# Cross-attention block after the MLP: the turned output moved to the bank of the exponentials, its low part to GpSimd, value copies to ScalarE, and the MLP's residual adds re-placed

**Profiler page.** How to read it: one execution, slowest core, us unless ns; L and a number is a source line. 1 busy time by engine, 2 the same in 40 slices (tenths; PEclk the granted TensorE clock), 3 DMA queues, 4 the chain that set the end, 5 groups by cost and what they waited for, 6 DMA issues and landing times.

```text
span 1475.1 us, 27504 instructions
## 1 busy us (share of the span) xinstructions
PE 1411.4 (96%) x11643; PEld 1248.0 (85%) x11643; DVE 895.8 (61%) x1929; ACT 612.0 (41%) x993; POOL 317.1 (21%) x310
## 2 busy tenths in 40 slices
PE   4999999999999999999999999999899898997998
PEld 3899999999998889999999999888897667686797
DVE  6566757666666676766666666676345656566332
ACT  4534343343333663334333434365224443436431
POOL 4201101101011111110101101124763321133364
PEclk7999999999999999999999999999999987987899
DMA  5000000000000000000000000101010000000001
GB/s 174 30 30 2 29 2 29 29 2 29 30 1 30 2 30 2 29 30 1 30 29 1 30 30 1 34 1 33 1 33 1 30 2 1 1 1 2 1 16 42
DMA packets 29008, 30.59 MB, mean 21 GB/s; under 512 B 652, under 2 KB 28884, under 8 KB 28884
## 3 DMA queue, kind: packets, MB, share of 16 engines
q1 hardware_dynamic: 28660, 28.72, 6.1%
q10 hardware_dynamic: 226, 0.10, 0.0%
HBM read 26.73 MB, written 2.10 MB: 20 GB/s over the span
## 4 chain that ended last, share of the span: by engine, by line
PE 91%; DVE 6%; ACT 1%; issue 1%; DMA 1%; POOL 0%; SPq 0%; DVEq 0%; ACTq 0%
PE pair_q L196 12%; PE pair_q L197 12%; PE pair_q L198 12%; PE pair_c L787 8%; PE pair_c L196 6%; PE pair_c L197 5%; PE pair_c L198 5%; PE pair_l L758 5%; PE pair_k L196 4%; PE pair_k L198 4%; PE pair_k L197 4%; PE pair_l L957 2%; PE pair_l L941 2%; PE pair_k L923 2%; PE pair_c L804 1%; DVE EXP L1376 1%
## 5 line engine op out<-in xcount | busy, mean ns | idle before, releaser
L591 POOL TENSOR_TENSOR WLO<-W,WHI 128x512 fp32r<-128x512 f32 x68 | 85.6, 1291 | 754.4 <-DVE WHI L1254 754.4
L1187 DVE STREAM_TRANSPOSE PRT<-PR 32x256 f32<-32x256 f32 x512 | 223.3, 436 | 8.4
L1039 ACT ACTIVATE QT<-pair_q,PB 128x512 f32<-128x512 f32 x128 | 87.9, 687 | 195.6 <-PE pair_q L198 195.6
L1195 DVE TENSOR_TENSOR CLO<-pair_c,CHI 128x512 fp32r<-128x512 f32 x128 | 87.8, 690 | 131.8 <-ACT CHI L1032 131.7
L196 PE MATMUL pair_c<-WHI,CHI 128*128 128x256 f32 x512 | 153.7, 300 | 0.8 <-DVE CLO L1195 0.8
L196 PE MATMUL pair_q<-WHI,C_HI 128*128 128x256 f32 x512 | 149.5, 292 | 0.0
L197 PE MATMUL pair_q<-WLO,C_HI 128*128 128x256 f32 x512 | 144.6, 282 | 0.0
L197 PE MATMUL pair_c<-WLO,CHI 128*128 128x256 f32 x512 | 144.5, 282 | 0.0
L198 PE MATMUL pair_q<-WHI,C_LO 128*128 128x256 f32 x512 | 144.5, 282 | 0.0
L198 PE MATMUL pair_c<-WHI,CLO 128*128 128x256 f32 x512 | 144.3, 282 | 0.0
L1202 DVE TENSOR_TENSOR X<-X,pair_c 128x512 f32<-128x512 f32 x128 | 88.0, 687 | 83.6 <-PE pair_c L198 82.9
(11 more groups left out here) (237 smaller groups left out, 3319.5 us busy)
## 6 DMA issues: line engine op xcount, KB each, us to landing
W<-in_wall SPq DMA_DIRECT2D x18, 1024.0 KB, 5.5
V<-in_ctx SPq DMA_DIRECT2D x4, 512.0 KB, 5.5
X<-in_x SPq DMA_DIRECT2D x4, 512.0 KB, 6.5
XN<-in_w SPq DMA_DIRECT2D x2, 1024.0 KB, 5.4
out<-X SPq DMA_DIRECT2D x4, 512.0 KB, 3.0
wraw<-in_qw SPq DMA_DIRECT2D x1, 256.0 KB, 3.0
wraw<-in_kw SPq DMA_DIRECT2D x1, 256.0 KB, 4.0
wraw<-in_vw SPq DMA_DIRECT2D x1, 256.0 KB, 4.4
```

The source lines that it names most:

```text
L591: i = e.tensor_tensor(dst[:, j, :, :], W[a][:, j, :, :], hi[:, j, :, :].bitcast(F32), ALU.subtract)
L1039: e.activation(QT[:, h, :], PROJ[h], ACT.Identity, bias=PB[a][:, 0, h:h + 1]).then_inc(q_out, 1)
L1187: i = e.transpose(PRT[b * S + z:b * S + z + 32, :, b * S + y:b * S + y + 32], PR[b * S + y:b * S + y + 32, :, z:z + 32])
L1195: e.tensor_tensor(CLO[:, h, :], CB2[h], CHI[:, h, :].bitcast(F32), ALU.subtract).then_inc(c_lo, 1)
```

**Starting point.**

| | before |
|---|---|
| median time | 1477.31 us (3 runs, 1474.48 to 1477.33) |
| time of the profiled execution | 1476.83 us |
| span of the profiled execution | 1475.1 us |
| mean granted clock of TensorE | 0.964 |
| busy: TensorE | 1411.4 us (96%) |
| busy: VectorE, ScalarE, GpSimd | 895.8, 612.0, 317.1 us |

**Reference program.**

```python
def second_block(x, latents, attention_mask, ...):      # x = context, latents = result of the first block
    residual = latents
    h = concatenate([x, latents], axis=1)
    q = (latents @ q_w + q_b).reshape(b, k_len, NH, DH)
    kv = (h @ kv_w + kv_b).reshape(b, p + k_len, NH, DH, 2)
    kmat, v = kv[..., 0], kv[..., 1]
    attn = einsum('bkhd,bnhd->bhkn', q, kmat) / DH
    attn = where(full_mask[:, None, None, :], attn, -inf)
    attn = softmax(attn)
    attn_out = einsum('bhkn,bnhd->bkhd', attn, v).reshape(b, k_len, H)
    attn_out = attn_out @ out_w + out_b + residual
    out = rmsnorm(attn_out, postnorm_w)
    out = gelu(out @ mlp_w1 + mlp_b1) @ mlp_w2 + mlp_b2
    return out + residual
```

**Modification.**

- OUTS is now the first 128 columns of TURNED's bank. `turn_out` waits for this step's copy of the turned exponentials (`tl_out`), and the next `turn_exps` waits until ScalarE has taken OUTS out (`ao_full`). `weighted` no longer waits for `ao_lo`.
- ScalarE copies OUTS twice: the high part, and then in full into the new SBUF buffer AOF. GpSimd makes the low part from AOF, four steps later; VectorE no longer does.
- The copies of the projected values out of PSUM (`values_out`) go from VectorE to ScalarE. The four value projections of group 0 move from ahead of the loop into its steps 0 and 1.
- The steps that carry the next group's latents, projections and values move: TURN_AT 0 to 2, and the others by one or two steps; the same for the output products, squares and norms of the last group.
- In the first block's MLP the residual add of group 0 moves from tile 19 to 12 (the second from 21 to 20), the bias adds from tiles 18, 20, 22, 26 to 5, 15, 20, 24, and `owh` from tile 12 to 11.

```diff
-        TURNED, SUMS, OUTS = LB2[0], LB2[1][:, 0:JP * VW], LB2[1][:, P:2 * P]
+        TURNED, OUTS, SUMS = LB2[0], LB2[0][:, 0:P], LB2[1][:, 0:JP * VW]
+        AOF = [at(f"AOF{a}", 29.75 + a / 2, [P, DC, S]) for a in range(2)]
...
-            e.tensor_copy(dst[HALF[0], 2 * u:2 * u + 2, :, 0:DH], part[HALF[0], :, :, :])
-            e.tensor_copy(dst[HALF[1], 2 * u + 1, :, 0:DH], part[HALF[1], 0, :, :])
-            e.tensor_copy(dst[HALF[1], 2 * u, :, 0:DH], part[HALF[1], 1, :, :]).then_inc(vl_out, 1)
-        TURN_AT, PROJECT_AT, VALUES_AT = 0, {2: 0, 3: 1, 5: 2, 6: 3, 8: 4, 9: 5}, {10: 0, 12: 1, 13: 2, 14: 3}
+            e.activation(dst[HALF[0], 2 * u:2 * u + 2, :, 0:DH], part[HALF[0], :, :, :], ACT.Copy)
+            e.activation(dst[HALF[1], 2 * u + 1, :, 0:DH], part[HALF[1], 0, :, :], ACT.Copy)
+            e.activation(dst[HALF[1], 2 * u, :, 0:DH], part[HALF[1], 1, :, :], ACT.Copy).then_inc(vl_out, 1)
+        TURN_AT, PROJECT_AT, VALUES_AT = 2, {3: 0, 4: 1, 6: 2, 7: 3, 9: 4, 10: 5}, {11: 0, 12: 1, 14: 2, 15: 3}
...
-        OUT_AT = {D3: 0, D3 + 1: 1, D3 + 2: 2, D3 + 3: 3, D3 + 5: 4, D3 + 6: 5}
-        ROOT_AT, NORM_AT = D3 + 8, {D3 + 9: 0, D3 + 10: 1, D3 + 11: 2}
-        SQUARE_AT = {D3 + 3: 0, D3 + 5: 1, D3 + 8: 2}
+        OUT_AT = {D3: 0, D3 + 1: 1, D3 + 2: 2, D3 + 4: 3, D3 + 6: 4, D3 + 7: 5}
+        ROOT_AT, NORM_AT = D3 + 9, {D3 + 10: 0, D3 + 11: 1, D3 + 12: 2}
+        SQUARE_AT = {D3 + 3: 0, D3 + 6: 1, D3 + 9: 2}
...
             @block.gpsimd
-                    if q in (18, 20, 22, 26):
-                        bias2(e, mlp0, (18, 20, 22, 26).index(q))
+                    if q in (5, 15, 20, 24):
+                        bias2(e, mlp0, (5, 15, 20, 24).index(q))
...
+                def context_lo(b):
+                    e.wait_ge(ao_hi, b + 1)
+                    e.wait_ge(ao_full, b + 1)
+                    toks = slice(b * S, (b + 1) * S)
+                    e.tensor_tensor(H_LO[:, :, toks], AOF[b % 2][:, :, :], H_HI[:, :, toks].bitcast(F32),
+                                    ALU.subtract).then_inc(ao_lo, 1)
                 for s in range(STEPS):
                     masked_queries(s)
+                    if s >= 9 and s % 2 == 1:
+                        context_lo((s - 9) // 2)
...
+                for b in range((STEPS - 8) // 2, B):
+                    context_lo(b)
                 out_base(e, G - 1)
...
             @block.tensor
                 for i in range(6):
                     project(e, 0, i)
-                for u in range(4):
-                    project_v(e, 0, u)
...
                 def turn_exps(s):
                     e.wait_ge(expl_done, s + 1)
                     if s >= 1:
                         e.wait_ge(tl_out, s)
+                    if s >= 4:
+                        e.wait_ge(ao_full, (s - 2) // 2)
...
                 def weighted(s):
-                    if s >= 2:
-                        e.wait_ge(ao_lo, s // 2)
...
                 def turn_out(b):
                     e.wait_ge(an_done, 2 * b + 2)
+                    e.wait_ge(tl_out, min(2 * b + 4, STEPS))
+                    if b >= 1:
+                        e.wait_ge(ao_full, b)
                     e.transpose(OUTS, AN[b % 2][:, :, :, :].rearrange("p m j d -> p (m j d)"),
                                 ident[:, :]).then_inc(at_done, 1)
...
+                    if s < 2:
+                        project_v(e, 0, 2 * s)
+                        project_v(e, 0, 2 * s + 1)
...
             @block.scalar
-                        e.activation(H_HI[:, :, b * S:(b + 1) * S], OUTS.rearrange("p (h k) -> p h k", h=2),
-                                     ACT.Copy).then_inc(ao_hi, 1)
+                        part = OUTS.rearrange("p (h k) -> p h k", h=2)
+                        e.activation(H_HI[:, :, b * S:(b + 1) * S], part, ACT.Copy).then_inc(ao_hi, 1)
+                        if b >= 2:
+                            e.wait_ge(ao_lo, b - 1)
+                        e.activation(AOF[b % 2][:, :, :], part, ACT.Copy).then_inc(ao_full, 1)
...
+                        if i in VALUES_AT:
+                            values_out(e, g, VALUES_AT[i])
+                    if s < 2:
+                        values_out(e, 0, 2 * s)
+                        values_out(e, 0, 2 * s + 1)
...
             @block.vector
-                    if q in (19, 21, 28):
-                        add(e, mlp0, (19, 21, 28).index(q))
+                    if q in (12, 20, 28):
+                        add(e, mlp0, (12, 20, 28).index(q))
...
-                    if s >= 5 and s % 2 == 1:
-                        b = (s - 5) // 2
-                        e.wait_ge(ao_hi, b + 1)
-                        toks = slice(b * S, (b + 1) * S)
-                        e.tensor_tensor(H_LO[:, :, toks], OUTS.rearrange("p (h k) -> p h k", h=2),
-                                        H_HI[:, :, toks].bitcast(F32), ALU.subtract).then_inc(ao_lo, 1)
...
-                        if i in VALUES_AT:
-                            values_out(e, g, VALUES_AT[i])
```

More of the change, by code:

```diff
@@ L292, in program @@
         al_done, rl_done, an_done = sem("al_done"), sem("rl_done"), sem("an_done")
-        at_done, ao_hi, ao_lo = sem("at_done"), sem("ao_hi"), sem("ao_lo")
+        at_done, ao_hi, ao_full, ao_lo = sem("at_done"), sem("ao_hi"), sem("ao_full"), sem("ao_lo")
         m_in, m_hi, m_split = sem("m_in"), sem("m_hi"), sem("m_split")
@@ L681, in _ @@
                         out_base(e, (s - D3 + 1) // 2)
-                    if s == D3 + 12:
+                    if s == D3 + 13:
                         norm_lo(e, norm1, 0, 0)
-                    if s == D3 + 13:
+                    if s == D3 + 14:
                         norm_lo(e, norm1, 0, 1)
-                    if s == D3 + 14:
+                    if s == D3 + 15:
                         norm_lo(e, norm1, 0, 2)
+                for b in range((STEPS - 8) // 2, B):
+                    context_lo(b)
                 out_base(e, G - 1)
@@ L1011, in _ @@
                     out_product(e, v, KB2)
-                e.wait_ge(tl_out, STEPS)
                 down(e, mlp1, 0)
@@ L1119, in _ @@
                     project_out(e, 0, i)
+                e.wait_ge(v_one, 2)
                 e.wait_ge(eps_set, 1)
@@ L1326, in _ @@
                         e.tensor_copy(wh[:, :, :, :], wraw[:, :, :, :]).then_inc(wh_done, 1)
-                    if q == 12:
+                    if q == 11:
                         e.wait_ge(ow_in, 16)
@@ L1347, in _ @@
                 add(e, mlp0, G - 1)
[L1348 to L1351, removed]
                 for s in range(STEPS + 4):
@@ L1394, in _ @@
                     if s in NORM_AT:
-                        if s == D3 + 9:
+                        if NORM_AT[s] == 0:
                             e.wait_ge(m_split, 2)
```

**Forecast.** TensorE, busy 96% of the span, was taken as the bound; 4 + 2 (MLP) + 15 (net waits) + 3 (pipeline start) + 4 (clock) = 28 us, so 1449 us, range 1434 to 1467 us.

**After the run.** Run time went down by 2.5%.

The changed kernel takes 1440.44 us (median; 1436.07 to 1440.84) against 1477.05 us of the kernel before measured with it: ratio 0.9751, 95% interval 0.9726 to 0.9776, or 36.6 us less. The profiled execution has a span of 1438.7 us against 1475.1 us.

What follows compares the result with a forecast made beforehand.

Steps and rivals of the forecast that it cites:

- The weighted sums' wait for the low part goes away: Attention loop: the 22.9 us wait for VectorE's low part, in 16 of 32 odd steps, goes away entirely.
- What comes back: Attention loop: the output's transpose waiting for the exponentials' copy, and ScalarE's second copy, cost 8 us in about ten light steps.
- The clock: Attention loop: fewer pauses hold TensorE's clock up for longer; only 4 us counted, as the last light steps keep pauses.
- The gain in idle time: Attention loop: the weighted sums' 22.9 us wait removed, less 8 us of new waits, net 15 us.
- The pipeline's start, 3 us: Start of the attention loop: group 0's value projections, moved into steps 0 and 1, fill the pipeline's start, 3 us.
- The MLP, 6 us: First MLP: a 4.0 us wait before a `down` matmul goes with the earlier residual add, plus about 2 us of clock.
- The other side: Attention loop: ScalarE waits of about 1 us in all 32 odd steps return 30 us, about 1479 us; slower, chance 0.05.

**Why the prediction was right, and which of its terms were not.**

The prediction was 1449 us in a range of 1434 to 1467 us, faster with chance 0.90; measured were 1440.44 us, 36.6 us less than before where 28 us were forecast.

**The main cause.** In the attention block TensorE paused, mostly for 1.3 to 1.5 us, in 16 of the 32 odd steps, because the weighted sums and the finished output shared a PSUM bank, and VectorE's low part of that output had to be subtracted out of it first. TensorE's clock was at 1.2 GHz for some 77 us of the block's 274 us, most of it because of these pauses: with them filled, 257 us at a mean clock of 0.95 leave about 26 us. Putting the output into the exponentials' bank, with the low part taken off that path, alone made the kernel 31.1 us faster of the 36.6 us. The rest is the MLP's part, 5.0 us alone.

**The weighted sums' wait for the low part goes away: right.** It was 22.9 us in 16 steps, and none of it is left. That it existed for the shared bank is in line with the Trainium skill, page "PSUM — Partial Sum Buffer", section "PSUM bank collisions raise a hardware error": two engines must not be in the same bank and partition quadrant at once, even at other columns. No run here tried the collision itself.

**What comes back: sized too low.** The prediction gave back 8 us, for new waits of about 0.7 us in some ten light steps, and kept 15 us. The output's transpose waited 15.3 us in 19 of the 32 steps. The place was right: 15 of these waits, 10.3 us, were for ScalarE's copy of the exponentials, which ended 0.1 us before the transpose. What was off is the number of steps, and four waits for VectorE's normalised sums, 5.0 us, that were left out. ScalarE's second copy of the output, which the prediction also charged for, was last in 12 steps, and left TensorE a gap of only 0.05 us in each. TensorE's idle time in the block fell by 6.0 us only, and by 9.7 us with the bank move alone.

**The clock: the step that failed.** The gain from a higher clock was put at 4 us, "because the last light steps keep pauses". It was worth 23.4 us of busy time of the same 2435 matmuls (243.4 to 219.9 us). The trace had the price before the change: a mean clock of 0.72 from 1240 to 1270 us, 16 weighted sums in 1.04 us at the lower level and 0.65 us at the full one. About 77 us at the lower clock, where a group takes 1.04 us instead of 0.65 us, hold some 29 us to be won, and that sum was not made. That the pauses themselves lower the clock, and not the kind of work, was shown by leaving every wait in the old kernel and putting matmuls that nobody reads into the pauses: 18.7 us faster, with more work, and the block's clock 0.95 instead of 0.86. The block's idle time as a whole fell only from 30.9 to 24.9 us in the changed kernel; the waits of 1 us or more fell from 17 (25.8 us) to nine (13.1 us), and to five (9.4 us) with the pauses filled, at a clock of 0.95 in both. Whether their length or their number decides was not tested. The clock still falls in the last group, where the output products and norms leave pauses. In the Trainium skill, page "TensorE: Matmul & The Clock Gate", the section "A second HAM failure mode: psum-queue depth-cycling" describes a kernel whose clock swings between its two levels because TensorE idles briefly between groups of matmuls; the traces here agree, 0.86 with the pauses and 0.95 with them filled.

**The two errors met.** The gain in idle time was overrated (15 us forecast, 6.0 us measured in the block) and the clock underrated (4 us forecast, 23.4 us measured). That the sum came out within a quarter of the 36.6 us is in part luck.

**The pipeline's start, 3 us: not there.** The value projections of group 0 were to fill the first two steps. With group 0's value projections ahead of the loop again, and all the old steps for projections and values, the kernel took 1440.23 us, the same. The first scores of the second group (the seventeenth step) end 66.7 us after the start of the block in the changed kernel and 66.9 us after it with the old places. Against the kernel before, steps 0 and 1 became longer (3.74 and 5.21 us instead of 2.23 and 3.92 us).

**The MLP, 6 us: right, and so was the reading behind it.** Its stretch became 6.9 us shorter in the trace. The 4.0 us were the wait for the bank pair's residual add and not for GpSimd, whom the trace names: with the bias adds alone moved the wait was still 3.2 us, and with the residual adds moved too it was gone. Alone this part gave 5.0 us (1472.84 against 1477.84 us). Its one profiled execution, the slowest of ten, gave its 7.0 us back in the attention block, at a clock of 0.83. Why the clock was lower there stays open.

**The other side.** The prediction's way to a slower kernel was waits of about 1 us on ScalarE in all 32 odd steps, 30 us in all (with its own terms it comes to about 1478 us, and not to the 1479 us given). The transpose did wait for ScalarE, but 10.3 us in 15 steps. ScalarE, with the value copies and twice the output copies, is 146 us busy in a block of 245 us. Its value copies were not tried by themselves. The bank move alone (1446.36 us) and the changed kernel with the old places (1440.23 us) differ by 6.1 us, in the MLP's part and these copies; the block takes 242.6 us in the one and 243.4 us in the other, so the copies give nothing there that can be seen.

**What to carry to other kernels.**

Where TensorE's clock lies between its two levels in a stretch in which it hardly ever waits, the short pauses in it can cost more than their own length, as here: count the time at the lower clock beside the idle time, and price it from one group of instructions that the trace shows at both levels. Filling the pauses with matmuls nobody reads is a cheap test of that price, before the dependency that makes them is taken apart. Where an instruction waits for two engines, compare the ends of both before believing the one that the list of waits names. And a PSUM bank shared by two results ties the next write to the slowest reader of either, so ask which bank's next writer comes late enough.

**What the runs showed of the hardware.**

- Pauses of mostly 1.3 to 1.5 us in TensorE's work, none over 2.9 us, went with a mean granted clock of 0.86 in the attention block (17 waits of 1 us or more); with matmuls in them, which left idle times of mostly 0.4 to 0.7 us there, it was 0.95.
- VectorE's cast of 128x512 took 1.85 us beside GpSimd's bias add (2.34 us), 0.72 us in the tile before, and 0.43 us in the median of the kernel's 64 casts.
- GpSimd took 0.46 us for the 128x128 low part from SBUF that VectorE made in 0.28 us out of PSUM; no matmul waited for it, only one weight load, for 0.2 us.
